# x ahead of the weights in the up pass, and half of h scaled on GpSimd in the down pass, in a macaron layer

**Trace summary.** One profiled execution on the slowest core, in us unless ns is written; L12 is line 12 of the kernel. 1 busy time (PEld: TensorE's weight loads), 2 busy tenths in 40 slices (PEclk: granted clock), 3 DMA queues, 4 the chain that ended last, 5 costly groups with the idle time before them and its releaser, 6 DMA issues.

```text
span 1655.9 us, 26592 instructions; the slowest of 8 cores (1638.3 to 1655.9 us)
## 1 busy us (share of the span) xinstructions
PE 1409.5 (85%) x8800; PEld 767.5 (46%) x8800; DVE 1153.5 (70%) x1534; ACT 778.4 (47%) x997; POOL 302.4 (18%) x377
## 2 busy tenths in 40 slices
PE   1367799999785887888899999955799999999996
PEld 1133344445453443445566666622355555554553
DVE  7877766888656998934677776633767777677662
ACT  5765445778643443433455555522334343443331
POOL 5442213445410111100222222110000000000000
PEclk9978878899997998998999999976899999999998
DMA  6555325479742899926121111173010010100100
GB/s 199 164 160 152 96 71 181 163 210 274 214 166 94 230 266 284 265 80 226 57 78 75 63 57 52 61 270 114 1 52 27 35 43 27 46 32 26 39 14 26
DMA packets 54934, 194.12 MB, mean 117 GB/s; under 512 B 6608, under 2 KB 8912, under 8 KB 50960
## 3 DMA queue, kind: packets, MB, share of 16 engines
q1 hardware_dynamic: 49968, 183.76, 33.9%
q0 software_dynamic: 4832, 8.65, 3.2%
HBM read 135.50 MB, written 65.54 MB: 121 GB/s over the span
## 4 chain that ended last, share of the span: by engine, by line
PE 66%; DVE 18%; issue 7%; ACT 4%; DMA 3%; DVEq 1%; POOL 1%; SPq 0%; ACTq 0%; POOLq 0%
PE psd L609 9%; PE psg L596 9%; PE psu L596 9%; PE psg L520 7%; PE psu L520 7%; PE psd L544 6%; PE psP L676 6%; PE psP L697 3%; PE psT L494 3%; DVE wbm L1215 2%; DMA hin<-s_h 2%; PE psT L569 2%; DVE hq L1233 2%; PE psP L790 2%; DVE wq L1233 2%
## 5 line engine op out<-in xcount | busy, mean ns | idle before, releaser
L1566 POOL TENSOR_TENSOR wl<-wl,wiv 128x1024 f32<-128x1024 f32 (+1 forms) x68 | 168.0, 2471 | 209.2 <-DVE wiv L1221 209.2
L520 PE MATMUL psg<-Wcg,xqT 128*128 128x512 bf16 (+1 forms) x768 | 194.8, 403 | 12.6 <-DVE hc L1280 6.8
L520 PE MATMUL psu<-Wcu,xqT 128*128 128x512 bf16 (+1 forms) x768 | 184.8, 388 | 0.0
L596 PE MATMUL psg<-Wg,xqT 128*128 128x512 bf16 (+1 forms) x768 | 170.7, 366 | 1.4 <-ACT xqT L1032 1.4
L596 PE MATMUL psu<-Wu,xqT 128*128 128x512 bf16 (+1 forms) x768 | 168.6, 362 | 0.0
L544 PE MATMUL psd<-Wd,hqT 128*128 128x512 bf16 x704 | 166.2, 395 | 0.0
L609 PE MATMUL psd<-Wd,hqT 128*128 128x512 bf16 x704 | 156.1, 382 | 1.4 <-ACT hqT L1045 1.4
L494 PE MATMUL psT<-ident,wq 128*128 128x128 bf16 x528 | 48.3, 245 | 94.5 <-DVE wq L1233 78.8
L520 PEld LDWEIGHTS psu<-Wcu,xqT 128*128 128x128 bf16 x768 | 79.7, 104 | 91.7 <-issue 47.8
L520 PEld LDWEIGHTS psg<-Wcg,xqT 128*128 128x128 bf16 x768 | 78.2, 106 | 94.9 <-issue 60.7
L596 PEld LDWEIGHTS psu<-Wu,xqT 128*128 128x128 bf16 x768 | 75.4, 98 | 77.9 <-issue 1.6
(11 more groups left out here) (136 smaller groups left out, 2514.4 us busy)
## 6 DMA issues: line engine op xcount, KB each, us to landing
hin<-s_h SPq DMA_DIRECT2D x16, 1408.0 KB, 10.5
s_h<-hc SPq DMA_DIRECT2D x80, 256.0 KB, 4.7
xin<-x SPq DMA_DIRECT2D x32, 512.0 KB, 7.8
wl<-wgate SPq DMA_DIRECT2D x22, 512.0 KB, 4.5
wl<-wup SPq DMA_DIRECT2D x22, 512.0 KB, 4.6
wl<-wdown SPq DMA_DIRECT2D x16, 512.0 KB, 5.5
s_x<-xin SPq DMA_DIRECT2D x16, 512.0 KB, 12.0
xl<-s_x SPq DMA_DIRECT2D x16, 512.0 KB, 4.3
```

The costliest lines, as they stand in the source:

```text
L520: m = t.matmul(ps[n % 2][:, 0:mw], xqT0[i][:, kk * 128:(kk + 1) * 128], Wc[w][c % 3][:, kk * mw:(kk + 1) * mw], start=(kk == 0), stop=(kk ...
L596: m = t.matmul(ps[n % 2][:, 0:mw], xT[:, kk * 128:(kk + 1) * 128], z["W" + w][:, DK * m0 + kk * mw:DK * m0 + (kk + 1) * mw], start=(kk == ...
L1566: done(g.tensor_tensor(wb(x), wb(x), over16(iv, nb), ALU.mult), name + "_scaled", *key)
```

**Starting point.**

| what | value |
|---|---|
| time, median of 2 runs | 1654.25 us (1649.53 to 1658.96) |
| profiled execution: time; span | 1657.4 us; 1655.9 us |
| spans of the 8 cores | 1638.3 to 1655.9 us |
| granted TensorE clock, mean, by core | 0.923 to 0.945 |
| busy in the span: PE; DVE; ACT; POOL | 85%; 70%; 47%; 18% |
| 150 to 200 us (up pass): PE; DVE; ACT busy; clock | 40.12; 36.98; 25.31 of 50 us; 0.87 |
| 200 to 250 us (up pass): PE; DVE; ACT busy; clock | 43.77; 33.17; 23.29 of 50 us; 0.75 |
| 250 to 300 us (up pass): PE; DVE; ACT busy; clock | 50.00; 34.99; 28.11 of 50 us; 0.81 |
| 550 to 600 us (down pass): PE; DVE; ACT busy; DMA share | 43.17; 47.71; 22.25 of 50 us; 0.96 |
| 600 to 650 us (down pass): PE; DVE; ACT busy; DMA share | 39.87; 41.18; 17.81 of 50 us; 1.03 |
| 650 to 700 us (down pass): PE; DVE; ACT busy; DMA share | 41.80; 47.60; 21.39 of 50 us; 1.00 |
| down products on PE (L544): first; last start | 533.1; 741.4 us |
| POOL product of a weight piece (L1566), mean | 2471 ns for nearly all 128x1024 |
| ACT rounding of a part of h (L922): min; max | 1362; 1584 ns |
| read of h, issue to landing: min; median; max | 8.4; 10.5; 19.6 us |

**Task.**

```python
def fp4_quant_dequant(x):                 # blocks of 16 along the last dim
    xb = x.reshape(shape[:-1] + (shape[-1] // 16, 16))
    scale = max(max(abs(xb)) / 6, 1e-12)
    xn = xb / scale
    q = GRID[searchsorted(MID, abs(xn))] * sign(xn) * scale
    return q.reshape(shape)
def fp4_linear(x, w):
    return einsum('bsk,nk->bsn', fp4_quant_dequant(x), fp4_quant_dequant(w))
def ffn(x):                               # 1024 -> 2816 -> 1024
    h = silu(fp4_linear(x, w_gate)) * fp4_linear(x, w_up)
    return fp4_linear(h, w_down)
x = x + 0.5 * ffn(layernorm(x))           # the change acts here
x = x + attention(layernorm(x))           # linear attention, 16 heads of 64
x = x + 0.5 * ffn(layernorm(x))
```

**Patch.** In the up pass, TensorE turns the x tile of a slot before the weight pieces of that slot, and ScalarE does its x work of a slot (copying the turned x, rounding, normalising) before it copies turned weight pieces. The numbering of the turned banks follows. In the down pass, VectorE no longer multiplies part B of h by its inverse scales: it stops after the inverse, GpSimd does the product, and ScalarE, which so far only rounded, first multiplies part B by 2^-64 in a pass of its own and then rounds it, as it does for weight pieces. Part A stays as it was.

```diff
@@ -497,13 +497,13 @@
 
     def up_tensor(t):
         for s in range(SLOTS):
-            for i in grids_in(s - 1):
-                t.wait_ge(*at("w_quantised", i))
-                turn0(t, ("w", i), wq[i % 3], 0, WPIECES[i][3] // 128)
             if XSTEP.get(s - 1, -1) >= 0:
                 i = XSTEP[s - 1]
                 t.wait_ge(*at("xq_made0", i))
                 turn0(t, ("x", i), xq0, 0, 8)
+            for i in grids_in(s - 1):
+                t.wait_ge(*at("w_quantised", i))
+                turn0(t, ("w", i), wq[i % 3], 0, WPIECES[i][3] // 128)
             n = s - LEAD
             if 0 <= n < NGU:
                 i, c = GU[n]
@@ -551,9 +551,9 @@
 
         out = []
         for s in range(SLOTS):
-            out += [("w", i) for i in grids_in(s - 1)]
             if XSTEP.get(s - 1, -1) >= 0:
                 out += [("x", XSTEP[s - 1])]
+            out += [("w", i) for i in grids_in(s - 1)]
         return out + [("h", i, q) for i in range(NT) for q in range(3)]
 
     def ffn_tensor(t, f):
@@ -909,9 +909,9 @@
         attention_scalar(s)
         ffn_scalar(s, 1)
 
-    def lower_round(s, x, name, *key):
-
-        s.wait_ge(*at(name + "_scaled", *key))
+    def lower_round(s, x, name, *key, scaled=None):
+
+        s.wait_ge(*at(scaled or name + "_scaled", *key))
         done(s.activation(x, x, AF.Identity, scale=P_M64), name + "_lowered", *key)
         s.wait_ge(*at(name + "_lowered", *key))
         done(s.activation(x.bitcast(I32), x.bitcast(I32), AF.Identity,
@@ -951,8 +951,6 @@
                     s.wait_ge(*at("h_made0", n - 2))
                 done(s.activation(sg0[n % 2][:, 0:mw], psg[n % 2][:, 0:mw], AF.Silu),
                      "silu0", n)
-            for i in grids_in(k - 1):
-                w_out(i)
             if XSTEP.get(k - 1, -1) >= 0:
                 i = XSTEP[k - 1]
                 u = TURN0[("x", i)]
@@ -970,13 +968,18 @@
                         s.wait_ge(*at("xq_made0", i - 2))
                     done(s.activation(xn0[i % 2][:], xin0[i % 4][:], AF.Identity,
                                       bias=r[:, 2:3], scale=r[:, 1:2]), "x_normed0", i)
+            for i in grids_in(k - 1):
+                w_out(i)
             for i in rounds_in(k):
                 lower_round(s, wl[i % 5][:, 0:WPIECES[i][3]], "w", i)
             if k in HSTEP:
                 round_h0(s, *HSTEP[k])
 
     def round_h0(s, k, p):
-        round_bits(s, h_half(k, p), "h0", k, p)
+        if p == "A":
+            round_bits(s, h_half(k, p), "h0", k, p)
+        else:
+            lower_round(s, h_half(k, p), "h0", k, p, scaled="h0B_scaled")
 
     def down_scalar(s):
         for k in range(1, NT + 1):
@@ -1315,9 +1318,9 @@
     def inverse_h0(v, k, p):
         v.wait_ge(*at(f"ld_hin{k % 3}", k))
         if k >= 1:
-            v.wait_ge(*at("h0_scaled", k - 1, p))
-        block_scale(v, "h0", h_half(k, p), HP[p][1] // 16, bmh0, shh0[p][k % 2], ivh0[p],
-                      k, p)
+            v.wait_ge(*at("h0_scaled" if p == "A" else "h0B_scaled", k - 1, p))
+        (block_scale if p == "A" else block_inverse)(
+            v, "h0", h_half(k, p), HP[p][1] // 16, bmh0, shh0[p][k % 2], ivh0[p], k, p)
 
     def grid_h0(v, k, p):
         o, w = HP[p]
@@ -1561,9 +1564,13 @@
         attention_pool(g)
         ffn_pool(g, 1)
 
-    def scale_blocks(g, x, iv, nb, name, *key):
+    def scale_blocks(g, x, iv, nb, name, *key, scaled=None):
         g.wait_ge(*at(name + "_inv", *key))
-        done(g.tensor_tensor(wb(x), wb(x), over16(iv, nb), ALU.mult), name + "_scaled", *key)
+        done(g.tensor_tensor(wb(x), wb(x), over16(iv, nb), ALU.mult),
+             scaled or name + "_scaled", *key)
+
+    def scale_h0(g, k):
+        scale_blocks(g, h_half(k, "B"), ivh0["B"], HP["B"][1] // 16, "h0", k, "B", scaled="h0B_scaled")
 
     def up_pool(g):
         for s in range(SLOTS):
@@ -1578,9 +1585,12 @@
             for i in pieces_in(s):
                 w = WPIECES[i][3]
                 scale_blocks(g, wl[i % 5][:, 0:w], wiv[i % 2], w // 16, "w", i)
+            if HSTEP.get(s) == (0, "B"):
+                scale_h0(g, 0)
 
     def down_pool(g):
         for k in range(1, NT):
+            scale_h0(g, k)
             if k == 3:
                 g.wait_ge(*at("gu0", NGU - 1))
                 g.wait_ge(*at("h_made0", NGU - 1))
```

**Predicted.** The prediction took a loop through x to bound the up pass, with no engine full, and a nearly full VectorE the down pass. It summed 1654 - 14 - 11 = 1629 us, range 1608 to 1648 us.

**Effect.** Change in run time: -1.4%.

The changed kernel takes 1636.22 us (median of 11 runs) against 1658.63 us (10 runs of the kernel before beside it): ratio 0.9855, 95% interval 0.9824 to 0.9885, so it is faster by about 24 us. The median of 11 holds three runs in which one die ran at a lower clock; the ratio leaves them out.

A forecast was written before the change was run, and what follows sets the result against it.

The forecast's parts named there:

- The sum: Whole kernel: 14 us saved in the up pass and 11 us in the down pass, from 1654 to 1629 us.
- That step: Down pass: 1.49 us less VectorE work for 15 tiles, at most 22 us; 11 us counted, with DMA share about 1.0.
- new pace of 11.5 us a tile: Down pass: VectorE's tile falls from 13 to 11.5 us, with TensorE, needing 11 us, just behind.
- The way to a slower kernel: Both passes: first product delayed, VectorE only waiting for h, GpSimd's product holding up ScalarE; about 1666 us, slower by over 2% 0.03.
- The other half of it: Up pass, while weights fill: weight copies wait behind rounding and normalising x, delaying the first product; part of the 1666 us case.
- the term: Up pass, six rounds: a round falls from 22.5 to 19 to 20 us, worth 15 to 20 us; 14 us counted.
- the step that failed: Up pass: with x first, the wait for the weights overlaps the x loop, leaving rounds of 19 to 20 us.
- a lower clock of TensorE: Up pass: a lower clock, 0.75 and 0.81 right behind, takes back part of 15 to 20 us, leaving 14 us.

**Why the prediction was right, and where its terms were off.**

**The sum.** The forecast was 1629 us, 25 us under the kernel before, and the change saved about 24 us (ratio 0.9855, 0.9824 to 0.9885), in two halves. The up pass in its new order, with the down pass as before, saved about 11 us (ratio 0.9933); the product of part B of h moved to GpSimd, with the up pass as before, saved about 11.6 us (0.9930). The forecast had 14 and 11. Two causes make up the gain: VectorE, which set the pace of the down pass, lost 1.49 us of work a tile, and the loop over x in the up pass came round faster because rounding and normalising x no longer stood behind the weight copies and x was turned ahead of them.

**Down pass: VectorE set the pace, and memory took back more than half.** The forecast took 1.49 us a tile, at most 22 us, off VectorE and counted 11 of it, because the DMA engines were busy and a shorter tile leaves less lead for the reads of h. That step held, by size and by reason, with about 8 us of the gain in the stage and 3 us ahead of it. From the first to the last down product the cores took 208.0 us before and 200.4 us after. In this stage each core also loads the attention weights; with those loads issued only at its end, the same move took the stage from 202.5 to 183.2 us. So moving the product is worth 19.4 us where the reads of h land in time and 7.7 us where they do not, and the difference of about 12 us is lost to the loads: a read of h landed in 11.2 us before (median, 540 to 690 us), 17.4 us after, and 7.8 us after with late loads, and VectorE's waits for h went from 6.7 us to 15.7 us and to none. The Trainium skill's page "DMA: Bandwidth & Descriptors" says under "Issuing engines are not separate DMA queues" that transfers share 16 DMA engines and interleave, whichever engine issues them; the three landing times above agree, as the loads are issued by GpSimd and the reads of h by SyncE. Another 3.0 us fall ahead of the first down product, where VectorE quantises the first tiles of h and TensorE waits for it; two products of part B stood there. From the start of the last group of up products to the first down product it is 20.0 to 20.4 us on all 24 cores traced with the product on VectorE, and 17.0 to 17.4 us on all 40 with it on GpSimd.

The forecast's new pace of 11.5 us a tile is what the stage shows without the loads: 183.2 / 16 = 11.45 us, with TensorE just busy enough that VectorE waits for it (22.1 us in eight waits). The way to a slower kernel that the forecast named, that GpSimd's product holds up ScalarE, shows with late loads as 5.4 us of TensorE's waits, of at most 0.5 us each, for ScalarE's copies of the turned h; the product took 3.4 us (forecast 3.1) and ScalarE's extra pass 1.27 us (forecast 1.4). The other half of it, that the first product comes late because weight copies wait while the weights fill, shows as 0.9 to 1.7 us a core: the first up product starts at 63.5 to 65.1 us before and at 65.0 to 66.6 us after.

**Up pass: the term was oversized, since its chain was read too short.** The forecast said that ScalarE's work on x starts 3 us late in a slot that also has a weight piece, and that a round of four slots would fall from 22.5 us to 19 to 20 us. It fell from 22.7 to 21.4 us. That the whole term came out at 11 us against 14 is in part luck: six rounds of 1.3 us are less than 8 us. On the core shown the last x tile is normalised 11.3 us earlier (231.4 and 220.1 us). Of this 2.1 us stand ahead of the first of the last five rounds, 4.8 us come from these rounds, and 4.4 us from the last tile itself, which before was normalised 4.0 us behind the weight turn of its slot and after 0.5 us ahead of it. The timelines show why the round fell by so little. In them psT holds what was turned, wq and xq are a weight piece and x on the grid, Wcu and xqT their turned copies, xn is x as it is rounded and normalised, and bmx its block maxima. Before, in a slot with both (first line: the weight turn):

```profile
182.01 1.01 PE L494 MATMUL psT<-ident,wq 128*128 128x128 bf16 x8 [4.61 <-DVE wq L1233]
...
183.11 1.01 ACT L941 COPY Wcu<-psT 128x1024 bf16<-128x1024 bf16 x1 [6.69 <-PE psT L494]
...
184.02 1.02 ACT L960 COPY xqT<-psT 128x1024 bf16<-128x1024 bf16 x1
...
184.92 1.16 ACT L922 ACTIVATE xn<-xn,carry 128x1024 int32<-128x1024 int32 x1
...
185.97 1.24 ACT L971 ACTIVATE xn<-xin,rs 128x1024 f32<-128x1024 f32 x1
...
187.38 1.22 DVE L1215 TENSOR_REDUCE bmx<-xn 128x64 f32<-128x1024 f32 x1 [2.93 <-ACT xn L971]
```

ScalarE waits 6.7 us for the weight turn, then copies weight and x, rounds, normalises, and VectorE waits 2.93 us for the normalised x. After, first a slot without a weight piece and then one with it:

```profile
164.95 0.61 PE L494 MATMUL psT<-ident,xq 128*128 128x128 bf16 x8
...
165.65 1.01 ACT L958 COPY xqT<-psT 128x1024 bf16<-128x1024 bf16 x1 [1.51 <-PE psT L494]
...
166.56 1.15 ACT L922 ACTIVATE xn<-xn,carry 128x1024 int32<-128x1024 int32 x1
...
169.01 1.22 DVE L1218 TENSOR_REDUCE bmx<-xn 128x64 f32<-128x1024 f32 x1 [1.53 <-ACT xn L969]
...
175.52 1.15 ACT L922 ACTIVATE xn<-xn,carry 128x1024 int32<-128x1024 int32 x1
...
176.57 1.23 ACT L969 ACTIVATE xn<-xin,rs 128x1024 f32<-128x1024 f32 x1
...
177.06 1.01 PE L494 MATMUL psT<-ident,wq 128*128 128x128 bf16 x8 [2.55 <-DVE wq L1236]
...
179.47 1.22 DVE L1218 TENSOR_REDUCE bmx<-xn 128x64 f32<-128x1024 f32 x1
```

In the slot with a weight piece x is rounded and normalised by 177.8 us, and VectorE takes it at 179.47 us without a wait: the 3 us are gone there, as forecast. But in the other slot the x turn (164.95 us) stands on TensorE behind the products of two slots, 8.7 us after the weight turn at 156.28 us, and rounding stands behind the copy of that turn; VectorE still waits 1.53 us there, and the round still runs through TensorE. VectorE now waits for TensorE's products too, 10.7 us in all from 115 to 232 us, where it was 1.0 us before. VectorE's waits for normalised x from 115 to 232 us tell the same, in the kernel before, in the changed one, and in the changed one with rounding and normalising put back behind the weight copies (total us, times, longest):

```profile
DVE bmx L1215 <- ACT xn L971: 19.2, 9, 2.9
```

```profile
DVE bmx L1218 <- ACT xn L969: 7.7, 5, 1.6
```

```profile
DVE bmx L1218 <- ACT xn L971: 19.0, 10, 3.3
```

So ScalarE's order is what takes these waits away. With rounding and normalising put back behind the weight copies, and x still turned and copied first, the round is 21.6 us and the first down product 2.9 us later (504.8 against 501.9 us, means of eight). With them ahead even of the copy of x, and x turned behind the weights again, VectorE has no such wait, the round is 19.5 us, as the forecast had it for the change, and the first down product is 8.0 us earlier (493.9 us). The reason was right, but the step that failed is that moving x as a whole ahead of the weights frees rounding from TensorE: it does so only in every second slot. How much of the 1.3 us a round comes from the early turn and how much from the early rounding is not settled. With turn and copy alone ahead 1.1 us of it stays, with rounding alone ahead more than the whole of it, so the two do not add.

**Clock.** The forecast took part of the gain back for a lower clock of TensorE. No such loss shows. In the profiled executions the clock from 250 to 300 us was 0.81 on six of eight cores before and 1.00 on all eight after. But the time is that of the slowest core, and in seven of the eight runs of the changed kernel that the ratio rests on the slowest core had a mean clock of 0.927 to 0.937, against 0.930 in the profiled execution before; so most of the 24 us was not given by the clock either.

**What to carry to other kernels.**

When a step is moved ahead in an engine's queue, look at every slot kind in which it occurs and ask what it still stands behind; here rounding x depended on nothing that the copy ahead of it waited for, and putting it ahead of every copy took a round to 19.5 us, where the early turn of x gave 21.6 us. Work taken off the busiest engine shortens the step, and with it the lead of the prefetch (here the reads of h landed in 17.4 us instead of 11.2 us, and 12 of 19 us were lost); before counting the gain, see whether other transfers of the same stretch could be issued elsewhere. A term of a sum that is forecast with a loss to contention can be tested by moving the other traffic away and reading the length of the stage alone.

**What the runs showed of the hardware.**

**TensorE's clock in a filled stretch went with its clock in the stretch ahead.** From 250 to 300 us TensorE is busy for 49.6 to 50.0 of 50 us in all traces. Its granted clock there was 1.00 (2.4 GHz) on some cores and 0.81 on others of the same execution, a mix of 2.4 and 1.2 GHz. Windows 250 to 300 us of the kernel before, cores 1 and 4 (length of the window; busy us of PE, PEld, DVE, ACT, POOL; then the clock):

```profile
250.00:300.00 50.00, 50.00 (x234) 22.83 (x232) 34.99 (x43) 28.11 (x33) 17.94 (x8) 0.81 0.53 180
```

```profile
250.00:300.00 50.00, 50.00 (x287) 24.87 (x286) 38.47 (x53) 36.34 (x42) 26.28 (x10) 1.00 0.68 216
```

In eight profiled executions (64 cores) every core with a mean clock of 0.81 or less from 160 to 250 us, where TensorE waits in every round, had 0.81 from 250 to 300 us, and every core with 0.89 or more had 1.00. With x behind the weights as before 14 of 16 cores had 0.81, in the executions with any of the new orders 10 of 48; 16 of these 48 cores, none of them at 0.81, are of the two kernels that move rounding apart from the turn, which ran on another chip. In one execution of the kernel before, the cores at 1.00 began the down products at 516 us and the others at 526.8 to 533.1 us, so this is worth some 14 us on a core. It fits that the profiled execution after, with all cores at 1.00, is 35 us shorter than that before while the medians differ by about 24 us. That fewer waits cause the higher clock fits these counts, but it is not shown: no run sets the clock by itself, and on that other chip the kernel before, with x behind the weights, had mean clocks of 0.935 to 0.949 in five of seven runs, where its cores at 1.00 in the trace above had 0.941 and 0.945. It stays open why two cores of the same execution part.

**GpSimd's product waited for VectorE's grid step, which was not slowed.** The product of part B took 2.37 us for the first tile on every core, where VectorE does nothing beside it. In all 15 later tiles VectorE's grid step of part B of the tile before begins just ahead of it and takes 1.43 us (1.49 us in the kernel before, where no product ran beside it). On the changed kernel's cores the grid step begins 0.2 us ahead of the product, so it ends 1.2 us into it, and the product takes 3.42 us, 1.05 us more than alone. With late loads one product on each core begins 0.5 us behind the grid step, which then ends 0.9 us into it, and takes 3.12 us, 0.75 us more:

```profile
560.88 1.43 DVE L1236 SCALAR_TENSOR_TENSOR hq<-hin,shh0B 128x1280 bf16<-128x1280 bf16 x1
561.41 3.12 POOL L1569 TENSOR_TENSOR hin<-hin,ivh0B 128x1280 f32<-128x1280 f32 x1 [8.18 <-DVE ivh0B L1224]
```

What the product loses is thus what is left of the grid step, less 0.15 us. The Trainium skill's page "SBUF — State Buffer" says under "SBUF: two separate sides" that GpSimd and VectorE share a pair of ports, which a VectorE operation with two SBUF inputs and a GpSimd operation that reads SBUF each hold for a whole instruction, so that the later one waits for the earlier; these times agree.
